# Wo's transposed copy made by VectorE and DMA instead of TensorE, in a two-layer attention kernel on one core

**Profile.** The page is one execution under the profiler, slowest core; times in us unless marked ns, Lnnn a source line. Parts: engine busy times, 40 slices in busy tenths (PEclk is TensorE's granted clock), DMA queues, the critical chain, the costliest instruction groups (busy, mean ns, idle before and its releaser), DMA issues.

```text
span 443.6 us, 13487 instructions
## 1 busy us (share of the span) xinstructions
PE 435.1 (98%) x5876; PEld 349.7 (79%) x5876; DVE 282.9 (64%) x354; ACT 129.5 (29%) x207; POOL 129.9 (29%) x80
## 2 busy tenths in 40 slices
PE   7899999999999999999999999999999999999997
PEld 6787776888878888788887888788887788888876
DVE  2739995588537865378635885468844686457742
ACT  2327353134132331324113340313413232123300
POOL 3103450165003630056200670017500463015600
PEclk9999999999999999999999999999999999999999
DMA  6964422433233332414324241243320313200242
GB/s 188 313 184 104 110 47 52 105 79 93 84 85 67 94 117 72 100 41 105 106 50 103 61 114 72 49 108 88 105 79 20 80 39 98 74 3 1 73 121 95
DMA packets 40059, 39.70 MB, mean 89 GB/s; under 512 B 9042, under 2 KB 25794, under 8 KB 40002
## 3 DMA queue, kind: packets, MB, share of 16 engines
q1 hardware_dynamic: 39106, 37.90, 32.4%
q10 hardware_dynamic: 672, 0.84, 0.7%
q0 software_dynamic: 224, 0.12, 0.1%
HBM read 13.66 MB, written 8.39 MB: 50 GB/s over the span
## 4 chain that ended last, share of the span: by engine, by line
PE 91%; DVE 3%; POOL 1%; ACT 1%; DMA 1%; ACTq 1%; issue 1%; DVEq 0%
PE work L811 54%; PE work L852 19%; PE score L894 5%; PE av L911 5%; PE score L774 3%; PE av L811 2%; DMA w_sb<-in_L_cond_weights_dram 1%; POOL prob L339 1%; PE work L824 1%; ACT x L372 1%; DVE rowmax L584 1%; DVE turned_x L552 1%; DVE prob L577 1%; POOL prob L334 0%; DVE wvT_l L525 0%
## 5 line engine op out<-in xcount | busy, mean ns | idle before, releaser
L334 POOL TENSOR_TENSOR prob<-prob,rowmax 128x1024 f32<-128x1024 f32 x32 | 61.4, 1920 | 249.2 <-DVE rowmax L584 249.2
L339 POOL TENSOR_TENSOR prob<-prob,rowinv 128x1024 f32<-128x1024 f32 x32 | 62.9, 1965 | 28.6 <-DVE rowinv L590 28.5
L588 DVE TENSOR_REDUCE rowsum<-prob 128x16 f32<-128x1024 f32 x32 | 39.0, 1218 | 22.6 <-ACT prob L418 22.6
L811 PE MATMUL work<-wvT_h,x1T_l 128*128 128x512 f32 x124 | 49.3, 398 | 0.2 <-DVE wvT_l L525 0.2
L577 DVE TENSOR_TENSOR prob<-score,mask 128x1024 f32<-128x1024 f32 x32 | 38.6, 1210 | 16.4 <-PE score L894 16.4
L372 ACT ACTIVATE KT<-work 128x512 f32<-128x512 f32 x30 | 17.9, 598 | 104.6 <-PE work L811 104.0
L811 PE MATMUL work<-wvT_h,x1T_h 128*128 128x512 f32 x124 | 48.4, 390 | 0.0
L811 PE MATMUL work<-wvT_l,x1T_h 128*128 128x512 f32 x124 | 48.3, 390 | 0.0
L811 PE MATMUL work<-x1T_h,wqT_l 128*128 128x512 f32 x116 | 47.5, 410 | 0.3 <-DVE x1T_l L557 0.3
L811 PE MATMUL work<-x1T_h,wkT_l 128*128 128x512 f32 x120 | 47.0, 392 | 0.0
L811 PE MATMUL work<-x1T_l,wkT_h 128*128 128x512 f32 x120 | 46.7, 389 | 0.0
(11 more groups left out here) (124 smaller groups left out, 679.4 us busy)
## 6 DMA issues: line engine op xcount, KB each, us to landing
probT<-probT SPq DMA_DIRECT2D x64, 128.0 KB, 2.3
out_dram<-x SPq DMA_DIRECT2D x31, 256.0 KB, 2.0
x_sb<-in_x_dram SPq DMA_DIRECT2D x30, 256.0 KB, 4.5
x1T<-turned_x SPq DMA_DIRECT2D x112, 64.0 KB
prob<-in_L_cond_Wk_dram SPq DMA_DIRECT2D x2, 512.0 KB, 7.2
x<-in_L_cond_Wv_dram SPq DMA_DIRECT2D x1, 1024.0 KB, 7.2
x<-in_L_cond_Wo_dram SPq DMA_DIRECT2D x1, 1024.0 KB, 6.2
attnT_h<-V SPq DMA_DIRECT2D x16, 64.0 KB, 2.6
```

What stands on the lines that cost most here:

```text
L334: nc.gpsimd.tensor_tensor(prob[:, c], prob[:, c], broadcast(rowmax, c), ALU.subtract).then_inc(shifted, 1)
L339: nc.gpsimd.tensor_tensor(prob[:, c], prob[:, c], broadcast(rowinv, c), ALU.mult).then_inc(normed, 1)
L588: nc.vector.reduce_sum(rowsum[:, c, :], prob[:, c], AX_X).then_inc(summed, 1)
L811: last = nc.tensor.matmul(bank, left[a](c), right[b](c), start=(n == 0), stop=(n == 3 * C - 1))
```

**Old kernel.**

- time, median of 3 runs: 445.45 us (445.44 to 445.58)
- profiled execution, its own time: 445.32 us
- its span in the profile: 443.6 us
- granted TensorE clock over the span: 1.00
- TensorE busy: 435.1 us, 98% of the span
- VectorE busy: 282.9 us, 64%
- ScalarE busy: 129.5 us, 29%
- GpSimd busy: 129.9 us, 29%

**Computes.**

```python
x = x + einsum('bct,bcd->bdt', x, weights[conditions])      # x: (64, 64, 512), weights: (200, 64, 64)

def proj(x, W):
    y = einsum('bsd,ed->bse', x, W)                         # W: (512, 512), 16 heads of 32
    return y.reshape(b, s, 16, 32).transpose(0, 2, 1, 3)
q, k, v = proj(x, Wq) * beta, proj(x, Wk), proj(x, Wv)      # beta: one number per batch
scores = where(causal, einsum('bhqd,bhkd->bhqk', q, k) / sqrt(32), lowest)
out = einsum('bhqk,bhkd->bhqd', softmax(scores), v)
x = x + einsum('bsd,ed->bse', out.transpose(0, 2, 1, 3).reshape(b, s, 512), Wo)
```

**Change tried.** Wo is turned by VectorE like wv, into probT, a tile not yet in use, and moved from there into attnT_l by sixteen DMAs. ScalarE issues the first eight, four behind its copy of wq2's high part and four behind that of wq3; SyncE issues the other eight between wv's sixteen and the third group's x. The load of wo is now issued ahead of the second group's x. The sixteen transposes of wo on TensorE go away; ScalarE and VectorE split wo from attnT_l instead of PSUM, at the same places of their order. The memset of a part of probT, which GpSimd did at the start, comes after the moves of wo. Banks of PSUM are dealt out anew for v, the wait for wv's low part is taken chunk by chunk, and of the third group's condition weights the first is now loaded with the others.

```diff
--- before.py
+++ after.py
@@ -34,8 +34,7 @@
 
 
     FIRST = {"wq0": 0, "wq1": 1, "q0": 0, "wk0": 3, "q1": 2, "wk1": 1, "k0": 0, "wq2": 3, "k1": 2, "wq3": 1, "q2": 0,
-             "wk2": 3, "q3": 2, "wk3": 1, "k2": 0, "k3": 2, "wo0": 3, "v0": 0, "wo1": 1, "v1": 2, "wo2": 3, "v2": 0,
-             "wo3": 2, "v3": 1}
+             "wk2": 3, "q3": 2, "wk3": 1, "k2": 0, "k3": 2, "v0": 0, "v1": 1, "v2": 2, "v3": 0}
     STEADY = {f: n % 2 for n, f in enumerate("q0 k0 q1 k1 q2 k2 q3 k3 v0 v1 v2 v3 o0 o1 o2 o3".split())}
     BANKS = 4
 
...
@@ -201,9 +200,24 @@
                              cond_w[bass.ds(s, 1)].rearrange("o c d -> (o c) d")).then_inc(loaded, 16)
 
 
+
         turned_wv = V[:].rearrange("q p d -> q (p d)").rearrange("q (j c b) -> q j c b", c=C, b=B32)
 
-        moved_wv = attnT_h[:].bitcast(F32)
+        turned_wo = probT[:].rearrange("q c h k -> q (c h k)")[:, 0:C * D].rearrange("q (j c b) -> q j c b", c=C, b=B32)
+        turned_w = {"wv": turned_wv, "wo": turned_wo}
+        moved_w = {"wv": attnT_h[:].bitcast(F32), "wo": attnT_l[:].bitcast(F32)}
+
+        def move_turned(engine, to, turned, moved, features=range(R)):
+
+            for k in features:
+                for i in range(R):
+                    engine.dma_start(to[k * B32:(k + 1) * B32, :, i * P:(i + 1) * P],
+                                     turned[i * B32:(i + 1) * B32, k:R * C:R, :, :].rearrange("q c p b -> q c (p b)")
+                                     ).then_inc(moved, 16)
+
+        def move_weight(engine, k, features=range(R)):
+            engine.wait_ge(w_turned[k], C)
+            move_turned(engine, moved_w[k], turned_w[k], w_moved[k], features)
 
         block = ctx.enter_context(nc.Block())
 
@@ -220,23 +234,11 @@
                 for b in batches:
                     load_one_w(sp, g, b, loaded[b])
 
-            def move_turned(to, turned, moved, features=range(R)):
-
-                for k in features:
-                    for i in range(R):
-                        sp.dma_start(to[k * B32:(k + 1) * B32, :, i * P:(i + 1) * P],
-                                     turned[i * B32:(i + 1) * B32, k:R * C:R, :, :].rearrange("q c p b -> q c (p b)")
-                                     ).then_inc(moved, 16)
-
             def move_x1T(g, features=range(R)):
                 sp.wait_ge(x1_turned, g * PAIRS).then_inc(moving, 1)
                 if not (isinstance(g, int) and g == 1):
                     sp.wait_ge(x1T_low, g * C)
-                move_turned(x1T, turned_x1, x1T_moved, features)
-
-            def move_wv():
-                sp.wait_ge(wv_turned, C)
-                move_turned(moved_wv, turned_wv, wv_moved)
+                move_turned(sp, x1T, turned_x1, x1T_moved, features)
 
             def move_prob(g, n):
                 sp.wait_ge(turned, g * C + 2 * n + 2)
@@ -266,18 +268,19 @@
                 g = sec.g
                 if sec.first:
                     sp.wait_ge(layer_full, 2)
+                    sp.dma_start(raw["wo"], w_chunks["wo"]).then_inc(raw_loaded["wo"], 16)
                     load_x(1)
                     load_w(1, W1_SP, [w_loaded] * GB)
-                    sp.dma_start(raw["wo"], w_chunks["wo"]).then_inc(raw_loaded["wo"], 16)
-                    move_wv()
+                    move_weight(sp, "wv")
+                    move_weight(sp, "wo", range(2, R))
 
                     sp.wait_ge(layer_full, 4)
                     load_x(2)
-                    load_w(2, range(1), [w_loaded] * GB)
                     move_x1T(1, range(R - 1))
+                    sp.wait_ge(probT_zero, 1)
                     move_prob(0, 0)
                     move_x1T(1, range(R - 1, R))
-                    load_w(2, range(1, GB), [w_loaded] * GB)
+                    load_w(2, range(GB), [w_loaded] * GB)
                     return
                 move_prob(g - 1, 1)
                 if g + 2 < G:
...
@@ -324,8 +326,6 @@
             nc.gpsimd.affine_select(out=tri[:, :], in_=tri[:, :], compare_op=ALU.is_ge, fill=MASKED, base=0,
                                     pattern=[[-1, P]], channel_multiplier=1).then_inc(tri_ready, 1)
 
-            nc.gpsimd.memset(probT[:, :, 0, :], 0.0).then_inc(probT_zero, 1)
-
             def broadcast(t, c):
                 return t[:, c, :].unsqueeze(2).to_broadcast([P, SLOTS, S])
 
@@ -343,6 +343,10 @@
                 for c in range(0, C, 2):
                     shift(g, c)
                     shift(g, c + 1)
+                    if isinstance(g, int) and g == 0 and c == 0:
+
+                        pool.wait_ge(w_moved["wo"], 16 * R * R)
+                        nc.gpsimd.memset(probT[:, :, 0, :], 0.0).then_inc(probT_zero, 1)
                     normalise(g, c)
                     normalise(g, c + 1)
 
@@ -382,10 +386,10 @@
                 copy(x1T_h[:, :, p * P:(p + 1) * P], av[:, p % 2, :].rearrange("q (c t) -> q c t", c=C)
                      ).then_inc(x1T_high, 1)
 
-            def wv_hi(c):
-                act.wait_ge(wv_moved, 16 * R * R)
-                copy(wT_h["wv"][:, c, :].rearrange("q (p i b) -> q i p b", p=PAIRS, b=B32),
-                     moved_wv[:, c, :].rearrange("q (i p b) -> q i p b", p=PAIRS, b=B32)).then_inc(wv_high, 1)
+            def turned_high(k, c):
+                act.wait_ge(w_moved[k], 16 * R * R)
+                copy(wT_h[k][:, c, :].rearrange("q (p i b) -> q i p b", p=PAIRS, b=B32),
+                     moved_w[k][:, c, :].rearrange("q (i p b) -> q i p b", p=PAIRS, b=B32)).then_inc(w_high[k], 1)
 
             def x1_copy(g, gen, p):
                 act.wait_ge(layer_full, 2 * g + p // 2 + 1)
@@ -428,11 +432,13 @@
                 weight_high(sec, "wk", 1)
                 k_copy(sec, 0)
                 weight_high(sec, "wq", 2)
+                move_weight(act, "wo", range(1))
                 k_copy(sec, 1)
                 weight_high(sec, "wq", 3)
+                move_weight(act, "wo", range(1, 2))
                 weight_high(sec, "wk", 2)
                 for c in range(C):
-                    wv_hi(c)
+                    turned_high("wv", c)
                 for p in range(PAIRS):
                     x1_copy(1, 1, p)
                 weight_high(sec, "wk", 3)
@@ -440,14 +446,14 @@
                 k_copy(sec, 2)
                 exp(0, 1)
                 k_copy(sec, 3)
-                weight_high(sec, "wo", 0)
+                turned_high("wo", 0)
                 v_copy(sec, 0)
-                weight_high(sec, "wo", 1)
+                turned_high("wo", 1)
                 v_copy(sec, 1)
-                weight_high(sec, "wo", 2)
+                turned_high("wo", 2)
                 exp(0, 2)
                 v_copy(sec, 2)
-                weight_high(sec, "wo", 3)
+                turned_high("wo", 3)
                 exp(0, 3)
                 for c in range(C):
                     x1T_hi(1, c, section_first)
@@ -514,19 +520,18 @@
                                         x1T_h[:, :, p * P:(p + 1) * P].bitcast(F32), ALU.subtract
                                         ).then_inc(x1T_low, 1)
 
-            def turn_wv(c):
+            def turn_weight(k, c):
                 if c == 0:
-                    dve.wait_ge(raw_loaded["wv"], 16)
-                nc.vector.transpose(turned_wv[:, :, c, :], raw["wv"][:, c, :].rearrange("q (j a) -> q j a", a=B32)
-                                    ).then_inc(wv_turned, 1)
-
-            def wv_lo(c):
-                dve.wait_ge(wv_high, c + 1)
-                nc.vector.tensor_tensor(wT_l["wv"][:, c, :].rearrange("q (p i b) -> q i p b", p=PAIRS, b=B32),
-                                        moved_wv[:, c, :].rearrange("q (i p b) -> q i p b", p=PAIRS, b=B32),
-                                        wT_h["wv"][:, c, :].bitcast(F32).rearrange("q (p i b) -> q i p b", p=PAIRS,
-                                                                                 b=B32),
-                                        ALU.subtract).then_inc(wv_low, 1)
+                    dve.wait_ge(raw_loaded[k], 16)
+                nc.vector.transpose(turned_w[k][:, :, c, :], raw[k][:, c, :].rearrange("q (j a) -> q j a", a=B32)
+                                    ).then_inc(w_turned[k], 1)
+
+            def turned_low(k, c):
+                dve.wait_ge(w_high[k], c + 1)
+                nc.vector.tensor_tensor(wT_l[k][:, c, :].rearrange("q (p i b) -> q i p b", p=PAIRS, b=B32),
+                                        moved_w[k][:, c, :].rearrange("q (i p b) -> q i p b", p=PAIRS, b=B32),
+                                        wT_h[k][:, c, :].bitcast(F32).rearrange("q (p i b) -> q i p b", p=PAIRS, b=B32),
+                                        ALU.subtract).then_inc(w_low[k], 1)
 
             def add_eye_0(a):
 
@@ -621,13 +626,14 @@
 
             def first_section(sec):
                 q_scale(sec, 0)
-                turn_wv(0)
+                turn_weight("wv", 0)
                 weight_low(sec, "wk", 0)
-                turn_wv(1)
-                turn_wv(2)
```

(38 more changed lines are left out.)

**Predicted.** TensorE bounds the kernel as a whole, but other engines bound the stretch from 37.4 us to the second group's q. Terms sum to about 0, with some tenths for a slower subtraction: 445.6 us, range 444.3 to 447.1.

**Outcome.** Run time went up by 0.86%.

Over 20 runs of each, the kernel after takes 451.68 us in the median against 445.63 us before, 6.05 us or 1.4% more. The ratio is 1.0086, with a 95% interval from 1.0064 to 1.0109. The single runs of the kernel after lie between 446.12 and 453.91 us, and their mean granted clock between 1.000 and 0.981; the profiled run, with 451.25 us and a clock of 0.985, is close to the median.

The account below looks back on a forecast made before the run.

Parts of the forecast that it names:

- about 0: Whole kernel: freed transposes off the path, added work in gaps, some tenths for a slower subtraction; 445.6 us, same 0.54.
- TensorE would only wait longer at the second group's q: End of first section: four transpose groups, about 1.8 us, leave TensorE; it waits about 2 us there instead of 0.30.
- The same exponentials and splits stand in the same order: Path from 37.4 us to the second group's q at 61.58 us: order of exponentials and splits unchanged.
- Some tenths for a slower subtraction: Wo's subtractions stay where they were with another source; some tenths of a us added to a sum of about 0.
- None of it lies on the path: Before the second group's q: about 1.8 us of TensorE transposes removed lies off the chain, which runs through other engines.
- The rival that was named: Wv's moves, until 35.2 us: two engines issuing stretch ten by 0.15 us each, end 1.5 us later, 447.0 us; slower 0.28.
- The added work: VectorE's four turns fill its idle 2.55 us; ScalarE's eight issues, about 0.67 us each, two waits; SyncE's eight follow wv's.

**Why the prediction was wrong.**

The forecast was no change, 445.6 us with a range to 447.1 us; the kernel takes 451.68 us, 6.05 us more than before. The main cause is TensorE's clock: with matmuls of no use put into TensorE's waits at the start and at the end of the first section, and the whole change left in, the clock stayed at 1.00 and the kernel took 446.90 us. So about 4.8 of the 6 us are what two stretches of some 7 us at the half clock cost (3.6 us, if the seven slowest of the 20 runs of the kernel after are left out). Its own runs agree: the one with a mean clock of 1.000 took 446.12 us, the others had 0.981 to 0.992 and took 447.95 us or more.

The step that failed is the sum of "about 0": it counted a longer wait of TensorE as costing nothing, and it had no term for the start of the kernel. In the two profiled executions, 6.0 us apart, the start brought 3.82 us (2.80 us of it in the stretch where the clock fell), a longer chain up to the second group's q 1.21 us, the half clock behind TensorE's waits 2.21 us, and what follows -1.24 us.

- **That TensorE would only wait longer at the second group's q was right in place and wrong in price.** The prediction took about 1.8 us of transposes from TensorE, saw that the other engines end that section, and counted the freed time as a harmless wait of about 2 us. TensorE did wait, 1.48, 1.26 and 1.12 us around the first attention product (before, 0.23 and 0.30 us). That is 3.3 us more, of which by estimate 1.8 us are the transposes and 1.2 us the longer chain told below. Within these waits the granted clock fell from 1.00 to 0.50, and it came back only at 71 us; from q to the next attention product it took 13.27 us instead of 11.06. The sum counted this wait at 0, and it cost 2.21 us in the speed of the work behind it. The Trainium skill (TensorE: Matmul & The Clock Gate, section "HAM oscillation — how this bites in real kernels") tells of a matmul kernel in which the waits between groups of matmuls bring the low clock back each time; this trace agrees, with 0.50 behind the three waits and 1.00 with the waits filled. With these three waits alone filled, the early fall remained and the kernel took 450.12 us. The transposes alone were not shown to bring the fall: with three quarters of them left out of the kernel before, the waits there were 1.33 and 0.40 us, and the clock stayed at 1.00 in the profiled execution and at 0.999 or 1.000 in nine of the twelve runs.

- **The first 14 us were not looked at, and most was lost there.** The diff changes no load there, but a condition weight of the first group landed later, VectorE's addition started at 11.75 instead of 10.73 us, TensorE waited for it, and the clock was 0.50 from 13 to 20 us. The second group's first layer started 3.82 us later: 1.02 us for the addition, and 2.80 us for the way from there (28.37 instead of 25.57 us, and 25.79 us with the waits filled). With that one load issued from another queue, ahead of the large weights, the clock stayed at 1.00 there and the kernel took 447.49 us, 4.2 us less. How long the weight takes to land goes with its place against SyncE's first load of a large weight, a part of wq. Issued 0.45 and 0.46 us ahead of that load, it landed in 3.96 and 4.21 us (the kernel before with fewer transposes, and as it was); 0.29 and 0.30 us ahead, in 4.56 and 4.76 us (the kernel after, and with all moves of wo issued by SyncE); 0.24 us behind, in 5.24 to 5.79 us (the two kernels with filled waits and the one with the memset put back); and 1.87 us ahead, issued by SyncE itself, in 3.59 us. That is read over eight traces; what shifts the two queues against each other is not settled. Three queues read their first index from the same tile at the same moment (2.1 us in the kernel before, done after 0.49, 0.66 and 0.96 us), and the order in which they got it differs: ScalarE's first load was issued at 3.22 us ahead of SyncE's at 3.60 us in the kernel before, in the kernel after nearly together with it (3.79 and 3.85 us), and at 3.52 us behind SyncE's at 3.34 us in four kernels that carry the whole change. A memset put back at the start changed nothing (451.58 us); with ScalarE's later issues of wo's moves taken away its first load went out at 3.32 us, just ahead of SyncE's at 3.34 us, but the weight landed late still (addition at 11.44 us; 450.49 us).

- **"The same exponentials and splits stand in the same order" held, but their chain grew by 1.2 us.** From the second group's first layer to its q it was 25.28 us before and is 26.49 us after. "Some tenths for a slower subtraction" pointed at the right instruction and looked at the wrong engine: by the rows, VectorE's subtractions of wo hold up GpSimd, whose operations are on the path. Wo's low part was computed from PSUM and is computed from SBUF now. The last shift ahead of the exponential, with the subtraction beside it, in the kernel before:

```profile
56.81 0.68 DVE L501 TENSOR_TENSOR woT_l<-av,woT_h 128x512 fp32r<-128x512 f32 x1
56.97 1.91 POOL L334 TENSOR_TENSOR prob<-prob,rowmax 128x1024 f32<-128x1024 f32 x1 [1.07 <-DVE rowmax L584]
```

  and in the kernel after:

```profile
61.16 0.68 DVE L531 TENSOR_TENSOR woT_l<-attnT_l,woT_h 128x512 fp32r<-128x512 f32 x1
61.32 2.28 POOL L334 TENSOR_TENSOR prob<-prob,rowmax 128x1024 f32<-128x1024 f32 x1 [0.70 <-DVE rowmax L589]
```

  That is 0.37 us; the two normalisations of the chain gain 0.22 us (4.09 us instead of 3.87 from the first's start to the second's end), the first split of x1T takes 0.30 us more (1.23 instead of 0.93; it ends 0.56 us behind the GpSimd operation beside it in both kernels, and that one takes 2.35 instead of 1.91 us, again beside a subtraction of wo), and the x1 copies start 0.33 us later against the first layer (41.61 and 40.12 us, before 37.46 and 36.30 us), behind the later landing of wv's last move. Together 1.22 us. The Trainium skill (SBUF — State Buffer, section "Who interferes with whom") says that a VectorE instruction with two SBUF inputs contends with a GpSimd instruction that reads SBUF, and one with at most one SBUF input, outside its two-port modes, does not. The trace agrees: 2.28 us beside a subtraction with two SBUF inputs, 1.91 us beside one that reads PSUM, and 1.90 us in the kernel after at 69.77 us, with no subtraction beside it. That this is the reason was read from the rows and not tried by itself.

- **"None of it lies on the path", said of the transposes, held up to the second group's q, and the gain came elsewhere.** With three quarters of these transposes simply left out of the kernel before, q began only 0.24 us earlier, and yet the kernel took 443.65 us, 1.7 us less. Two breaks in TensorE's own sequence, of 1.21 us at 76 us and 0.64 us at 430 us, were gone. They are gone in the kernel after too; from the attention at 72.6 us on it is 1.24 us shorter. The prediction's sum had no such term, and no row of the chain up to 62 us shows it. What causes the two breaks stays open.

- **The rival that was named came in small part.** It was that two engines issuing at once stretch wv's moves by 1.5 us in all and bring 447.0 us (445.6 and 1.5 make 447.1). The issue of the sixteen moves took 10.57 us after and 10.64 us before; the last of them landed 13.4 us behind the first issue instead of 12.9, and 0.33 us of that came through to the x1 copies. Whether the second engine did it was not tried by itself: with the memset put back, and both engines issuing, it was 13.0 us. The added work did mostly fall into gaps, as forecast.

**What to carry to other kernels.**

Work taken off the busiest engine in a stretch that other engines end becomes a wait of that engine; before counting it as free, look at what the wait does to the clock of the work behind it, and at how close to a fall the start of the kernel stands already. An operand that moves from PSUM to SBUF may lengthen another engine's operations, so the price of a replaced instruction is to be read on its neighbours as well. When a change reorders programs, compare the first microseconds of both traces, too, where nothing was edited, and the order in which the queues issue their loads there.

**What the runs showed of the hardware that was not expected.**

- The clock fell behind waits that are split by work: between 60.8 and 66.6 us TensorE ran its 128 matmuls of the attention product in two pieces among three waits, and the granted clock went from 1.00 (63 to 64 us) over 0.73 to 0.50 (65 to 66 us). With identity matmuls in these waits it stayed at 1.00.
- The same program differs from run to run by up to 7.8 us (446.12 to 453.91 us), with the mean clock from 1.000 to 0.981; with the waits filled the twelve runs lay within 1.5 us.
- TensorE stopped for about a microsecond inside a row of independent matmuls with no engine that it waited for (behind 11 of 16 at 76 us, in the kernel before), and the stop was gone when twelve transposes were left out far ahead of it.
- The same load of a condition weight, 16 KB, took 3.59 us to land when issued 1.87 us ahead of SyncE's first load of a large weight, and 5.24 to 5.79 us when issued 0.24 us behind it.
